# Masks and the last residual on TensorE, score copies on ScalarE, six PSUM banks, another order

**Profiler page.** How to read it: one execution, slowest core, us unless ns; L and a number is a source line. 1 busy time by engine, 2 the same in 40 slices (tenths; PEclk the granted TensorE clock), 3 DMA queues, 4 the chain that set the end, 5 groups by cost and what they waited for, 6 DMA issues and landing times. The chain is left out here.

```text
span 241.3 us, 4346 instructions; the slowest of 8 cores (237.6 to 241.3 us)
## 1 busy us (share of the span) xinstructions
PE 212.8 (88%) x1750; PEld 163.0 (68%) x1750; DVE 156.0 (65%) x319; ACT 80.7 (33%) x182; POOL 66.4 (28%) x75
## 2 busy tenths in 40 slices
PE   7499988989969999999998999989985499969990
PEld 6358765878857778768786578857664388645770
DVE  1104946386356922978578748998648974669985
ACT  2050557453093066131014257321324038110600
POOL 8000050300021052456213222456202530207303
PEclk9679999999999999999999999999999679995999
DMA  6899994000022000000000000000000000000011
GB/s 133 234 362 313 343 273 108 0 3 3 0 90 87 3 0 0 3 0 0 0 3 3 0 0 3 0 3 0 0 4 0 1 0 3 0 3 0 0 46 43
DMA packets 5236, 12.45 MB, mean 52 GB/s; under 512 B 2272, under 2 KB 3168, under 8 KB 4704
## 3 DMA queue, kind: packets, MB, share of 16 engines
q1 hardware_dynamic: 5216, 12.17, 16.5%
HBM read 11.64 MB, written 0.52 MB: 50 GB/s over the span
## 5 line engine op out<-in xcount | busy, mean ns | idle before, releaser
L528 PE MATMUL pw<-region,wb 128*128 128x256 f32 x96 | 25.0, 410 | 2.9 <-DVE region L1308 2.9
L1205 POOL TENSOR_TENSOR region<-region 128x512 f32<-128x512 f32 x16 | 20.3, 1271 | 21.8 <-DVE region L1455 21.8
L528 PEld LDWEIGHTS pw<-region,wb 128*128 128x128 f32 x96 | 18.5, 201 | 7.8 <-DVE region L1308 3.3
L554 PE MATMUL pw<-region 128*32 128x64 f32 (+2 forms) x448 | 19.0, 272 | 2.8 <-DVE region L1254 1.9
L522 PE MATMUL pw<-idle 128*128 128x256 f32 x86 | 21.2, 385 | 0.0
L1455 DVE TENSOR_TENSOR_SCAN region<-pw,region 128x256 f32<-128x256 f32 x32 | 20.0, 668 | 0.0
L554 PEld LDWEIGHTS pw<-region 128*32 128x32 f32 (+1 forms) x448 | 15.1, 146 | 7.2 <-DVE region L1254 3.2
L1271 DVE RECIPROCAL region<-pw 128x256 f32<-128x256 f32 x8 | 14.0, 1751 | 7.4 <-PE pw L554 7.4
L522 PEld LDWEIGHTS pw<-idle 128*128 128x128 f32 x86 | 15.7, 189 | 3.6 <-issue 1.6
L587 PE MATMUL pw<-wa,region 128*128 128x128 f32 x128 | 15.8, 274 | 1.2 <-ACT region L992 0.6
L587 PEld LDWEIGHTS pw<-wa,region 128*128 128x128 f32 x128 | 14.1, 141 | 3.0 <-issue 2.5
(11 more groups left out here) (176 smaller groups left out, 387.0 us busy)
## 6 DMA issues: line engine op xcount, KB each, us to landing
wb<-in_wb SPq DMA_DIRECT2D x1, 2240.0 KB, 17.6
wb<-in_wb SPq DMA_DIRECT2D x1, 2112.0 KB, 21.8
wb<-in_wb SPq DMA_DIRECT2D x1, 1152.0 KB, 23.3
hT<-in_h SPq DMA_DIRECT2D x2, 512.0 KB, 10.5
region<-in_nat SPq DMA_DIRECT2D x1, 1024.0 KB, 5.4
wa<-in_wa SPq DMA_DIRECT2D x1, 824.0 KB, 11.0
rows<-in_rows SPq DMA_DIRECT2D x1, 640.0 KB, 12.8
region<-in_x SPq DMA_DIRECT2D x2, 256.0 KB, 17.4
```

Source lines behind the costliest of these rows:

```text
L528: last = mm(out[:, m, :], weight(k)[:, m * P:(m + 1) * P], rhs(k), start=(k == 0), stop=(k == 1))
L554: return mm(out, lhs, rhs, start=first, stop=last, skip_group_check=True)
L1205: G.tensor_tensor(ab[t][i % 4][:, :, :, :], st[t][i % 2][:, :, :, :], r, ALU.mult).then_inc(pd_ok[t], 1)
```

**Old kernel.**

- time, median of 3 (lowest to highest): 243.8 us (242.78 to 244.04)
- the profiled execution: 243.04 us
- its span on the slowest core: 241.3 us (cores 237.6 to 241.3)
- TensorE busy: 212.8 us, 88%
- VectorE busy: 156.0 us, 65%
- ScalarE busy: 80.7 us, 33%
- GpSimd busy: 66.4 us, 28%
- 200 to 210 us: TensorE, VectorE busy; granted clock: 9.41, 4.64; 1.00
- 210 to 220 us: 7.16, 7.72; 0.81
- 220 to 230 us: 9.46, 9.27; 0.85
- 230 to 242 us: 5.59, 8.06; 0.92

**Task.**

```python
scores = jnp.einsum('bkgld,bksd->bkgls', q, k) * scale
scores = scores + encoder_attention_mask[:, :, None, :, :]
attn = jax.nn.softmax(scores, axis=-1)
out = jnp.einsum('bkgls,bksd->bkgld', attn, v)
out = out.transpose(0, 3, 1, 2, 4).reshape(b, l, H)
out = out @ Wo + bo
x = out + hidden_state
mu = jnp.mean(x, axis=-1, keepdims=True)
var = jnp.var(x, axis=-1, keepdims=True)
return (x - mu) * jax.lax.rsqrt(var + EPS) * gamma + beta
```

**Modification.** TensorE first writes the mask into the score banks, as a product of a 64-row selection matrix (`both`, loaded with `heads`) with the mask, 128x512 each, and the scores are added to it there. Of three pairs in four ScalarE copies the scores to SBUF, where VectorE takes the maxima and GpSimd subtracts them; of the fourth VectorE reads PSUM for both. Tile 1 uses banks 0 to 5 in place of 2 to 5. The residual of the last layer norm is added by a product with the identity, and the norm reads PSUM. All five orders in `FLOW` are new, from early stages on (that of TensorE is shown), the order of the first attention's score products too, and `WARM` has 17 products in place of 43.

```diff
-POOL_SUBTRACTS = ((1, 0, 0), (1, 0, 1), (1, 1, 0))
+COPIED = ((0, 0), (0, 1), (1, 0))
...
     "PE": (
-        "AAAAaWAaAAAAAaaAAAAAaAAAaBaBWaBBaBaBaABBBaBBBBBBaBBBBBBBBBaaBBBaaBBBBBBBaBBBBWbBBKbbbKbKbbbbabCbbbbb"
-        "CbbCCbbbbbbkbbCbCbCbbbCbbbCbkCbbbbkbCcCcccCcCcCccCccccCbccCcccc"
+        "AAAAWaAaAAAAAaAaAAAAAaAAaBaBAaBBaBaaBBBBaWBBBBBBBBBaaBBBBBBBaBBBBaaBBBBBaWBBBBbBbKBbbKbbaKbbbbCbbbbb"
+        "CbbbCCbbbbbbCCbkbCbbbCbbbCbbbbkkbMbCbCcMCcccCbcCcCccCcmcmccCcccCccc"
...
-    ("cturn", 0, 1): 6, ("cv", 0, 0): 4, ("gnorm", 3, 0): 1, ("gturn", 0, 0): 3, ("l2k", 0, 1): 1, ("mix2", 1, 0): 4,
-    ("norm0", 0, 1): 2, ("out1", 0, 1): 4, ("q3", 0, 1): 2, ("scan", 5, 1): 10, ("scan", 6, 0): 4, ("sum", 0, 0): 1,
-    ("vx", 1, 1): 1,
+    ("cturn", 0, 1): 2, ("mix2", 2, 0): 5, ("scan", 4, 0): 2, ("scan", 6, 1): 7, ("sum", 1, 0): 1,
...
-        def score_banks(layer):
-
-            return ps[2 * layer:2 * layer + 4]
...
+        SCORE_BANKS = {(0, 0, 0): (0, 1, 2, 3), (0, 0, 1): (0, 1, 2, 3), (0, 1, 0): (0, 1, 2, 3), (0, 1, 1): (0, 1, 2, 3),
+                       (1, 0, 0): (2, 3, 4, 5), (1, 0, 1): (2, 3, 4, 5), (1, 1, 0): (0, 1, 2, 3), (1, 1, 1): (4, 5, 0, 1)}
+        TURNED_BANKS = {**SCORE_BANKS, (1, 1, 0): (2, 3, 4, 5), (1, 1, 1): (2, 3, 0, 1)}
+        VALUE_BANK = {(0, 0): (0, 3), (0, 1): (0, 3), (1, 0): (2, 5), (1, 1): (4, 2)}
+        SUM_BANK = {(0, 0): (1, 2), (0, 1): (1, 2), (1, 0): (3, 4), (1, 1): (5, 3)}
...
-                    if p == 1:
-                        pe.wait_ge(*((s_ok[0], 2 * a + j + 1) if layer == 0 else (a_rd, t * 4 + j + 1)))
+                    if p == 1 and layer == 0:
+                        pe.wait_ge(s_ok[0], 2 * a + j + 1)
+                    elif p == 1 and t == 0:
+                        pe.wait_ge(cp_ok, j + 1)
+                        mask_scores(p, j, t)
+                    elif p == 1 and j == 1:
+                        pe.wait_ge(cp_ok, len(COPIED) + 1)
+                        mask_scores(p, j, t)
...
-                                                kz3[t][group(r), b, :, :], i == 0, i == 1)
+                                                kz3[t][group(r), b, :, :], False, i == 1)
                     last.then_inc(a_ps, 1)
 
+            def mask_scores(p, j, t):
+
+                for e in range(2):
+                    half = slice(S * e, S * e + S)
+                    into(ps[SCORE_BANKS[1, t, p][2 * j + e]][:, :], both[half, :], m3[t][half, 2 * p:2 * p + 2, :].unsqueeze(2).broadcast_to([S, 2, 4, S]), True, False)
...
+                elif name == "mask1":
+                    if i == 0:
+                        pe.wait_ge(ld_heads, 16)
+                        pe.wait_ge(m3_ok, t + 1)
+                    if i == 0 and t == 0:
+                        pe.wait_ge(o_sb, 2 * TURN[1, t])
+                        pe.wait_ge(kv_ok[1], 8)
+                        for j in range(2):
+                            mask_scores(0, j, t)
+                    elif i == 0:
+                        pe.wait_ge(x1_ok, TILES)
+                        mask_scores(0, 0, t)
+                        pe.wait_ge(o_sb, 2 * TURN[1, 0] + 1)
+                        mask_scores(0, 1, t)
+                    elif t:
+                        pe.wait_ge(o_sb, 2 * TURN[1, 0] + 2)
+                        mask_scores(1, 0, t)
...
                 elif name == "out1":
+                    pe.wait_ge(res_c2, t + 1)
                     for c in range(TT):
-                        pe.wait_ge(o_sb, 2 * TURN[1, t] + c + 1)
                         if c and k + c >= FIRST_FREE:
                             pe.wait_ge(*spare(k + c))
-                        dense_N(kn(bank(k + c)), lambda k, c: tC[t][:, k, tok(c)], lambda k: w("o3", k), tiles=[c]).then_inc(full(k + c)[0], 1)
+                        mm(bank(k + c)[:, 0:C], ident, c2[t][:, c, :], start=True, stop=False)
+                        pe.wait_ge(o_sb, 2 * TURN[1, t] + c + 1)
+                        for m in range(2):
+                            last = mm(bank(k + c)[:, 0:C], tC[t][:, m, tok(c)], w("o3", m), start=False, stop=(m == 1))
+                        last.then_inc(full(k + c)[0], 1)
...
+                elif name == "max1":
+                    if i:
+                        act.wait_ge(v3_ok, t + 1)
+                    for j in [j for j in range(2) if (i, j) in COPIED]:
+                        pair = slice(2 * j, 2 * j + 2)
+                        act.wait_ge(a_ps, 4 * TURN[1, t] + 2 * i + j + 1)
+                        A(pt[1][t][i][:, pair, :], scores(1, t, i, j), ACT.Copy).then_inc(cp_ok, 1)
...
-                if layer == 1 and p == 0:
-                    dve.wait_ge(m3_ok, t + 1)
                 for j in range(2):
                     pair = slice(2 * j, 2 * j + 2)
-                    src, less = scores(layer)[:, pair, :], pt[layer][t][p][:, pair, :]
-                    dve.wait_ge(a_ps, 4 * a + 2 * p + j + 1)
-                    if layer == 1:
-                        for i in range(2):
-                            at = slice(256 * i, 256 * i + 256)
-                            last = V.tensor_tensor(less[:, :, at].rearrange("p r (v s) -> p r v s", v=4), src[:, :, at].rearrange("p r (v s) -> p r v s", v=4),
-                                                   m3[t][:, 2 * p + i, :].unsqueeze(1).unsqueeze(1).broadcast_to([P, 2, 4, S]), ALU.add)
-                        last.then_inc(a_rd, 1)
-                        src = less
-                        dve.wait_ge(a_rd, t * 4 + 2 * p + j + 1)
...
+                    copied = layer == 1 and (p, j) in COPIED
+                    dve.wait_ge(*((cp_ok, len(COPIED) * t + 2 * p + j + 1) if copied else (a_ps, 4 * a + 2 * p + j + 1)))
+                    less = pt[layer][t][p][:, pair, :].rearrange("p r (g s) -> p r g s", g=g)
...
+                    src = less if copied else scores(layer, t, p, j).rearrange("p r (g s) -> p r g s", g=g)
...
-                    if (layer, p, j) not in POOL_SUBTRACTS:
+                    if not copied:
...
                         dve.wait_ge(*full(k + c))
-                        V.tensor_tensor(c1[t][:, c, :], kn(bank(k + c))[:, c, :], c2[t][:, c, :], ALU.add).then_inc(read(k + c)[0], 2)
-                        dve.wait_ge(*read(k + c))
-                        V.bn_stats(bns["C"][t][:, c, :], c1[t][:, c, :]).then_inc(bn_a["C"][t], 1)
+                        V.bn_stats(bns["C"][t][:, c, :], bank(k + c)[:, 0:C]).then_inc(bn_a["C"][t], 1)
```

More of the change, by code:

```diff
@@ L102 @@
     "W": [("fold_rows", 0), ("fold_first", 0), ("fold_weights", 0)],
+    "M": [("mask1", 0), ("mask1", 1)],
     "K": [("l2k", 0), ("l2v", 0), ("k3", 0)],
@@ L112 @@
     "PE": (
[L113 to L114 removed]
+        "AAAAWaAaAAAAAaAaAAAAAaAAaBaBAaBBaBaaBBBBaWBBBBBBBBBaaBBBBBBBaBBBBaaBBBBBaWBBBBbBbKBbbKbbaKbbbbCbbbbb"
+        "CbbbCCbbbbbbCCbkbCbbbCbbbCbbbbkkbMbCbCcMCcccCbcCcCccCcmcmccCcccCccc"
     ),
     "DVE": (
[L117 to L118 removed]
+        "AAAAAAAWaAAAAWaaAAaAAAaAaAABaaBBBaBaBaBBBaBBaBKBBKBaaBBBBBBBBBBBBBBBBBBaBaBBBaaWBBbBbbbkbbbbbCbCbMbb"
+        "bbbCbbbbCbbCbbCbbbbbbbCbCbbbCbCbmkbKbMkbccCCcCcCcccCcCcCcccccmCcccc"
     ),
     "ACT": (
[L121 to L122 removed]
+        "AAAAAaAAAAAaAaWAAaAaAAAAWaBaAaaBBaaBBBBBBBBBBBBBaBBBBBBBaBBBBaBBBaBBBaBBBBaBbaabbbBBbbKKbMKbbbCMbbbb"
+        "bbbbbCbbbbCbbbCbmCWCbbCbbCbkCbbbbbkkbCCcCccbcCcCccCbcCcmcccCCcccccc"
     ),
     "POOL": (
[L125 to L126 removed]
+        "AAaAAAAAAAAaAAAAAAAaWWAaaaaCaaABaKBBKaBaBacKaBBBBBCCcCBaBBBBBBBBBBBBcBcBBBWkBBkBkBBBCBBcBBBaBaaabBbb"
+        "bbbbbCbbbbbbbbbMMbCbcbbbbmbbbbbbbmbbcbbbbCbbbCbCCCcCccCcCCccccCCccc"
     ),
@@ L129 @@
         "aAaBaaABaWaABAABAAAaWBaABaBAAAaAAAaBAaWaAABBABaBBBBBBBBBBBbBbBBaBbBBKBBCabbBbaBCBbBbaKaBCBbbBBBbbCbb"
-        "bbbBbbbbbbbbKbbbCbCkbbbbbCCCbccCbccCccbkkCccCbCccccCbccbCcCccCc"
+        "bbbBbbbbbbbbKbbbCbCkbbbbbCCCMMbccCbccCccbkkCccCbCcmmcccCbccbCcCccCc"
     ),
@@ L247, in build @@
         heads = w("q0")[:, 0:2 * P].rearrange("p (a n) -> p a n", a=2)
+        both = w("q0")[:, 2 * P:3 * P]
         vec0 = ca["vec"][0]
@@ L356, in build, with scores @@
         vx = [pw[:, 2 * t:2 * t + 4, :].rearrange("p g (a n) -> p g a n", a=2) for t in range(TILES)]
-        def score_banks(layer):
-            return ps[2 * layer:2 * layer + 4]
-        def scores(layer):
-            return pw[:, 2 * layer:2 * layer + 4, :]
+        SCORE_BANKS = {(0, 0, 0): (0, 1, 2, 3), (0, 0, 1): (0, 1, 2, 3), (0, 1, 0): (0, 1, 2, 3), (0, 1, 1): (0, 1, 2, 3),
[3 more added lines that the diff above has]
+        SUM_BANK = {(0, 0): (1, 2), (0, 1): (1, 2), (1, 0): (3, 4), (1, 1): (5, 3)}
+        def scores(layer, t, p, j, banks=SCORE_BANKS):
+            first = banks[layer, t, p][2 * j]
+            return pw[:, first:first + 2, :]
         def flat(t):
@@ L409, in build @@
         k0_ok = sem("k0_ok")
-        m0_ok, m3_ok, a_rd, s_ok = sem("m0_ok"), sem("m3_ok"), sem("a_rd"), [sem(f"s_ok{p}") for p in range(2)]
```

(74 more changed lines are left out.)

10 lines of the change are left out of this document (3 added, 7 removed).

**After the run.** Faster: a run takes 4.8% less time than it did.

The kernel became faster: the ratio of its time to that of the kernel before is 0.9515, with a 95% interval of 0.9449 to 0.9581. Against 243.8 us that is 232.0 us, and the two executions behind the ratio took 231.97 and 231.5 us. Executions in which some cores ran at a lower clock than the others are left out of all ratios here; the raw median of the new kernel, 236.01 us, still holds three of them, and in the experiment with the masks from one half of the rows all were of that kind, so it has no ratio. The profiled execution took 231.97 us with a span of 230.1 us on its slowest core, where the one of before had 243.04 and 241.3 us.

The account below looks back on a forecast made before the run. The prediction took VectorE to set the end where the change acts; 5.5 us from the tail plus 2 us of shorter wait minus 2 us of masks gave 5.5 us, so 243.8 becomes about 238.3 us, range 234 to 243.5.

Parts of the forecast that it names:

- VectorE's tail gives back 5.5 us: Tile 1's last attention and norm: masks and residual leaving VectorE save 6.8 us, one ScalarE copy adds about 1.03 us.
- TensorE's wait for VectorE between the layers shrinks by about 2 us: At tile 0's masks, TensorE's 2.9 us wait for VectorE shrinks by about 2 us as VectorE loses those masks.
- The masks cost TensorE about 15 us, 2 us of them on the path: Sixteen mask products at about 0.95 us each; most of tile 1's six earlier ones fall in waits, 2 us on the path.
- the idle products that go: On TensorE, 26 fewer idle products of 0.48 us, 12.4 us, set against the masks' 15 us.
- Nothing changes ahead of tile 1's second norm: The stretch before tile 1's second norm: the forecast sum held no term for it.
- Fewer idle products and the new order might lower the clock: On TensorE, part of the strongest way to a slower kernel, with masks on the path; slower by over 0.5%: chance 0.12.
- a slower kernel, near 248 us: TensorE lacks room: tile 1's 5.7 us and most of tile 0's 7.6 us of masks on the path, lower clock; chance 0.12.

**Why the prediction was right in direction and wrong in size.**

The forecast gain was 5.5 us and the measured one 11.8 us, 11.2 us of it inside the profiled spans. Of these 11.2 us, 4.2 come from the tail, tile 1's last attention and norm, where VectorE was relieved, and the forecast had 3.5 us for it; 2.1 us come from the way ahead of tile 1's second norm, where it had nothing. The largest part, 4.9 us where the forecast had 2, is the middle, from tile 1's recurrent residual to VectorE's reading of its last feed-forward product. Its main cause is that TensorE no longer stands still between tile 1's recurrent layer and its feed-forward products, and so keeps its full clock: 1.00 from 190 to 195 us, where it was 0.50. Of the 4.9 us, 3.0 us are gone by the start of the first feed-forward product, with the waits, and 1.9 us behind it, with the clock. Two things had held TensorE there, and either of them was enough to take the gain away: tile 0's mask additions on VectorE, and ScalarE's reading of tile 1's keys, behind which the bank for tile 1's norm came free. The masks on TensorE and the copies on ScalarE took away the first, and the new order took away the second, by moving one stage: tile 1's key product of the last attention on TensorE, with its reading by ScalarE. With the new orders alone the kernel took 243.87 us, with everything but the orders and the table of idle products 247.46 us, and with both about 232 us. With only the key stage put back at its old place the new kernel took 241.66 us; with only that stage moved, the new kernel in the old orders went from 247.46 to 237.77 us.

Point by point:

- *VectorE's tail gives back 5.5 us* (masks and residual gone, one copy added). The size held: from tile 1's first scores to the last subtraction 4.3 us went, and 1.0 us in the final norm, 5.3 us together. The way to it did not: in the new kernel the chain runs over TensorE there, and the relief of VectorE alone is worth less. From VectorE's reading of tile 1's last feed-forward product to its last operation it was 39.7 us before, 37.8 us with the new kernel in the old orders, 39.5 us with the new orders alone and 35.5 us with both. So about half of these 4.2 us came only with both together, and that the size fits is in part luck.
- *TensorE's wait for VectorE between the layers shrinks by about 2 us.* This is the step that failed. The stretch shrank by 4.9 us. I had read one of two waits there, 2.9 us for VectorE, and passed over the other, 2.9 us for ScalarE's reading of the keys; and I had treated a wait as costing its own length. It cost more, as the products behind it ran at 1.2 GHz (granted clock 0.50): eight records of tile 1's next product took 3.78 us and now take 1.99 us. With the key stage put back, four groups of masks and scores behind the wait went from 4.2 to 8.0 us.
- *The masks cost TensorE about 15 us, 2 us of them on the path.* Mis-sized. The 16 masks take 8.5 us, since the two products of a pair use different halves of the 128 rows and run side by side; taken from the same half they took 15.3 us. But where they do get longer, all of it lies on the path: those 6.8 us more came back as 6.8 us at the end of a core that kept its clock. The stretch ahead of tile 1's first scores, where the new masks stand and idle products are gone, grew by 1.1 us. The forecast priced the idle products that go at 12.4 us and then put nothing for them into its sum; no run here takes them away alone.
- *Nothing changes ahead of tile 1's second norm,* which the sum put at nothing without a reason. 2.1 us went there. With the new orders alone the way from the first scan to that point was 82.0 us, as in the new kernel, against 83.4 us before, so 1.4 us of it come from the orders, with the shorter table of idle products. The remaining 0.7 us lie ahead of the first scan, which starts anywhere from 92.9 to 96.9 us on the eight cores before and from 91.8 to 96.2 us after, so a difference of this size between two cores shows nothing.
- *Fewer idle products and the new order might lower the clock,* which was part of the way to a slower kernel, near 248 us. The clock rose, with 17 of them in place of 43.

On the clock, the Trainium skill, page "TensorE: Matmul & The Clock Gate", section "HAM oscillation — how this bites in real kernels", describes a loop whose waits throttle TensorE again, so that the next products start cold. The traces agree in most places: with the key stage put back, the clock was 0.50 behind the waits of 1.55 and 2.93 us, and a group went from 1.13 to 2.08 us. They also show that a wait does not lower the clock each time: with the new kernel in the old orders, a wait of 2.9 us was followed by a clock of 0.50 on six cores and of 1.00 on the two others.

On the masks, the page "TensorEngine Tiling (Array Packing)" of the Trainium skill, section "Key Properties", says that tiles operate independently and different ones can run their products in parallel. The traces agree: 8.5 us in two row halves, 15.3 us in one.

What stays open: first, what decides whether the clock falls behind a wait. The kernel before, and the new one with the key stage put back, lost the clock in the middle on all eight cores of the profiled execution, the new kernel in the old orders on six. The 1.56 us wait that the new kernel keeps can do it as well: with the masks taken from one half of the rows, the clock fell behind it on five cores of eight. Second, what the rest of the new orders and the table of idle products are worth by themselves. The new kernel in the old orders with only the key stage moved is 5.8 us above the new kernel (237.8 against 232.0 us); its first scan to the residual takes 85.6 us (95.79 to 181.41) against 82.0 us, which is 3.6 us of it, and its tail behind the middle 37.8 us against 35.5 us; the parts of that were not separated. Nor were the six banks, the residual on TensorE and the new order of the first attention's scores, which every run of the new kernel here has.

**What to carry to other kernels.**

Price a wait of TensorE not only by its length but by what runs behind it: look at the granted clock around it, and compare the same product ahead of and behind the gap. Where several waits stand in front of the same work, list all of them before forecasting what one is worth, because taking away one may bring nothing and taking away both more than their sum. And price a product of few rows together with its neighbours: here the 64-row masks took 8.5 us when each pair used both halves of the rows, and 15.3 us when both used one half.

**What was not expected of the hardware.**

The lower clock outlasted the wait that it followed. With the key stage put back, the waits ended at 185.1 us, and TensorE was busy for 4.88 of 5 us from 185 to 190 us and for all of 190 to 195 us, both at a granted clock of 0.50; it was at 0.80 on the mean from 195 to 200 us and at 1.00 after that. So 4.5 us of waiting were followed by more than 9 us at half speed.

The same wait in the same place had two outcomes. With the new kernel in the old orders, all eight cores of one execution waited 2.9 us for ScalarE's reading of tile 1's keys. On six the clock fell to 0.50 and the way from tile 1's recurrent residual to the reading of its last feed-forward product took 22.1 to 23.6 us; on two it stayed at 1.00 and the way took 17.2 us. Without the wait it took 14.3 to 14.4 us. So on two cores the wait cost about its own length, and on six about 8 to 9 us.
